# Forming the low bf16 parts of two node tables on POOL, block by block, instead of on DVE by sets of seven

## The diff under test

The copy that makes the second part and the subtraction that makes the third leave DVE's end of a set (`split_step` in layer 0, two lines of `end_dve` for the send pass) and become two POOL instructions per block in `project`, with the semaphores `second` and `split`. POOL waits until DVE has written the block's `rest`; DVE waits, before it writes the same block's `rest` in the next set, until POOL has formed both parts. The three parts of the table for the MLP's other half (`q_table`) stay on DVE.

```diff
-def project(nc, c, tag, products, take_act, take_dve, end_dve=None, store=None):
+def project(nc, c, tag, products, take_act, take_dve, end_dve=None, store=None, table=None, width=0):
...
                         if take_act is not None:

                             dve.wait_ge(s.kept, i * SET + (p + 1 + SET))
+                            dve.wait_ge(s.split, i * SET + (p + 1))
...
+            @block.gpsimd
+            def _(pool):
+                if table is not None:
+                    pool.sem_inc(s.split, SET)
+
+                    def body(i, is_last):
+                        for p in range(SET):
+                            block = bass.ds(i * SET + p, 1)
+                            rest = s.rest[:, p:p + 1, 0:width]
+
+                            pool.wait_ge(s.taken, i * SET + (p + 1 + SET))
+                            nc.gpsimd.tensor_copy(table[:, block, 1, :], rest).then_inc(s.second, 1)
+                            pool.wait_ge(s.second, i * SET + (p + 1))
+                            nc.gpsimd.tensor_tensor(table[:, block, 2, :], rest, table[:, block, 1, :],
+                                                    ALU.subtract).then_inc(s.split, 1)
+
+                    run(pool, None, body)
+                    pool.wait_ge(s.split, (last + 2) * SET)
...
-def split_step(s, dve, i, table, width):
-
-    v = s.nc.vector
-    blocks = bass.ds(i * SET, SET)
-    rest = s.rest[:, :, 0:width]
-    dve.wait_ge(s.taken, i * SET + 2 * SET)
-    v.tensor_copy(table[:, blocks, 1, :], rest).then_inc(s.step, 1)
-    dve.wait_ge(s.step, i * 2 + 1)
-    v.tensor_tensor(table[:, blocks, 2, :], rest, table[:, blocks, 1, :], ALU.subtract).then_inc(s.step, 1)
-    dve.wait_ge(s.step, i * 2 + 2)
...
-    project(nc, c, "0", products, take_act, take_dve, end_dve, store)
+    project(nc, c, "0", products, take_act, take_dve, None, store, table, 2 * d)
...
         v.tensor_copy(q_table[:, blocks, 0, :], keep).then_inc(s.step, 1)
-        v.tensor_copy(x_table[:, blocks, 1, :], rest).then_inc(s.step, 1)
-        dve.wait_ge(s.step, i * 6 + 1)
+        dve.wait_ge(s.step, i * 4 + 1)
         v.tensor_tensor(keep, keep, q_table[:, blocks, 0, :], ALU.subtract).then_inc(s.step, 1)
-        dve.wait_ge(s.step, i * 6 + 2)
-        v.tensor_tensor(x_table[:, blocks, 2, :], rest, x_table[:, blocks, 1, :], ALU.subtract).then_inc(s.step, 1)
...
-    project(nc, c, "1", products, take_act, take_dve, end_dve)
+    project(nc, c, "1", products, take_act, take_dve, end_dve, None, x_table, W)
```

More of the change, by code:

```diff
@@ L793, in project @@
         s.keep = s.sb("keep", [P, SET, d])
-        (copied, turned, turned_copied, projected, s.kept, s.taken, s.biased, s.step, out0, out1) = s.sems(
-            "copied turned turned_copied projected kept taken biased step out0 out1")
+        (copied, turned, turned_copied, projected, s.kept, s.taken, s.biased, s.step, s.second, s.split,
+         out0, out1) = s.sems(
+            "copied turned turned_copied projected kept taken biased step second split out0 out1")
         s.out = (out0, out1)
@@ L970, in take_dve @@
         nc.vector.tensor_tensor(s.keep[:, p, :], s.keep[:, p, :], c.bias_f[:, :], ALU.add).then_inc(s.biased, 1)
-    def end_dve(s, dve, i):
-        split_step(s, dve, i, table, 2 * d)
     def store(s, sp, i, a, b):
         return sp.dma_start(c.tab_b.rearrange("(b p) n -> p b n", p=P)[:, bass.ds(i * SET + a, b - a), :], s.keep[:, a:b, :])
-    project(nc, c, "0", products, take_act, take_dve, end_dve, store)
+    project(nc, c, "0", products, take_act, take_dve, None, store, table, 2 * d)
 def load_blocks(eng, c, key, at, ahead, regs):
@@ L1339, in end_dve @@
         blocks = bass.ds(i * SET, SET)
-        rest, keep = s.rest[:, :, 0:W], s.keep[:, :, 0:hid]
+        keep = s.keep[:, :, 0:hid]
         dve.wait_ge(s.taken, i * SET + 2 * SET)
         v.tensor_copy(q_table[:, blocks, 0, :], keep).then_inc(s.step, 1)
-        v.tensor_copy(x_table[:, blocks, 1, :], rest).then_inc(s.step, 1)
-        dve.wait_ge(s.step, i * 6 + 1)
+        dve.wait_ge(s.step, i * 4 + 1)
         v.tensor_tensor(keep, keep, q_table[:, blocks, 0, :], ALU.subtract).then_inc(s.step, 1)
-        dve.wait_ge(s.step, i * 6 + 2)
-        v.tensor_tensor(x_table[:, blocks, 2, :], rest, x_table[:, blocks, 1, :], ALU.subtract).then_inc(s.step, 1)
-        dve.wait_ge(s.step, i * 6 + 4)
+        dve.wait_ge(s.step, i * 4 + 2)
         v.tensor_copy(q_table[:, blocks, 1, :], keep).then_inc(s.step, 1)
-        dve.wait_ge(s.step, i * 6 + 5)
+        dve.wait_ge(s.step, i * 4 + 3)
         v.tensor_tensor(q_table[:, blocks, 2, :], keep, q_table[:, blocks, 1, :], ALU.subtract).then_inc(s.step, 1)
-        dve.wait_ge(s.step, i * 6 + 6)
-    project(nc, c, "1", products, take_act, take_dve, end_dve)
+        dve.wait_ge(s.step, i * 4 + 4)
+    project(nc, c, "1", products, take_act, take_dve, end_dve, None, x_table, W)
 def send_pass(nc, c):
```

## What the kernel has to compute

```python
h = jnp.maximum(_layernorm(x), 0.0)
x = x + layer0(h, edge_index, edge_attr_70, ...)
h = jnp.maximum(_layernorm(x), 0.0)
x = x + layer1(h, edge_index, ...)

# layer0
ni, nj = x[src], x[tgt]
f = elu(concatenate([ni, nj, ni - nj, edge_attr[:, :65]]) @ Wf + bf) * mask
q, k = ni @ Wq, f @ Wk
a = tanh(q * k * scale @ Wa)
...
aggr = segment_sum(exp(a) / exp(segment_sum(a, src))[src] * f, src)
return (x + aggr) @ Wu + bu

# layer1
h = gelu(concatenate([x[row], x[col]]) @ mlp_w1 + mlp_b1)
edge_weight = sigmoid(h @ mlp_w2 + mlp_b2)
...
out = segment_sum((x @ conv_w)[row_f] * norm[:, None], col_f)
return out + conv_b
```

## Where the time went without the edit

| what | value |
|---|---|
| time, median of 3 runs | 8489.23 us (8488.8 to 8491.29) |
| profiled execution: time, span | 8488.29 us, 8486.5 us |
| PE busy | 5755.5 us, 68% |
| DVE busy | 5380.3 us, 63% |
| ACT busy | 4049.5 us, 48% |
| POOL busy | 6113.6 us, 72% |
| mean granted TensorE clock | 0.742 of full speed |

### Its profile

How to read it: one execution, slowest core, us unless ns; L and a number is a source line. 1 busy time by engine, 2 the same in 40 slices (tenths; PEclk the granted TensorE clock), 3 DMA queues, 4 the chain that set the end, 5 groups by cost and what they waited for, 6 DMA issues and landing times. The chain is left out here.

```text
span 8486.5 us, 205978 instructions
## 1 busy us (share of the span) xinstructions
PE 5755.5 (68%) x47384; PEld 4835.4 (57%) x47385; DVE 5380.3 (63%) x17135; ACT 4049.5 (48%) x12298; POOL 6113.6 (72%) x6748
## 2 busy tenths in 40 slices
PE   2777777777478887878864555554444578778887
PEld 2666666666366666666653444444444466657776
DVE  7666666666688888888875222222222477778888
ACT  4222222222377777777752222222222355558887
POOL 2777777777377777777762777777777766669998
PEclk9555555555699999999986555555555688989999
DMA  4222222222263333333340222222222233338887
GB/s 161 83 83 83 83 83 83 83 83 83 68 199 108 108 107 107 108 107 108 107 84 31 80 79 79 79 80 79 79 80 80 77 71 72 71 82 208 208 207 196
DMA packets 896744, 860.16 MB, mean 101 GB/s; under 512 B 351029, under 2 KB 750452, under 8 KB 896694
## 3 DMA queue, kind: packets, MB, share of 16 engines
q1 hardware_dynamic: 705928, 470.55, 21.7%
q0 software_dynamic: 184384, 386.29, 14.4%
q10 hardware_dynamic: 6382, 2.74, 0.1%
HBM read 529.46 MB, written 329.66 MB: 101 GB/s over the span
## 5 line engine op out<-in xcount | busy, mean ns | idle before, releaser
L1386 POOL DMA_INDIRECT rows_by_target<-send_msg,send_want x1660 | 1594.1, 960 | 651.7 <-issue 505.1
L1077 POOL DMA_INDIRECT layer_bt<-table_b,layer_row x1660 | 1567.4, 944 | 626.1 <-issue 488.7
L647 POOL DMA_INDIRECT rows_by_source<-sort_edge,sort_row_i x1612 | 1544.8, 958 | 644.4 <-issue 487.6
L1450 PE MATMUL send_ps_x<-lut_x,send_hot_t 128*128 x4980 | 871.5, 365 | 1034.4 <-ACT send_msg L1411 1022.5
L1450 PEld LDWEIGHTS send_ps_x<-lut_x,send_hot_t 128*128 128x128 bf16 x4980 | 648.5, 130 | 1213.1 <-issue 1142.7
L1430 DVE COPY send_msg<-send_ps_x 128x384 f32<-128x384 f32 x415 | 231.2, 557 | 1554.5 <-DMA rows_by_target<-send_msg,send_want 1554.5
L1236 PE MATMUL layer_ps_ag<-lut,layer_hot_t 128*128 x4980 | 840.2, 276 | 363.7 <-DVE layer_prod L1168 362.0
L1815 POOL TENSOR_SCALAR target_hot<-iota,target_dest,target_weight 128x128 f32<-128x128 f32 x902 | 777.3, 869 | 108.7 <-DVE target_weight L1903 102.2
L1403 ACT ACTIVATE send_hot_t<-send_ps_hot 128x512 bf16<-128x512 bf16 x415 | 247.8, 597 | 1192.2 <-PE send_ps_hot L999 1192.2
L1543 POOL TENSOR_SCALAR weights_hot<-iota,weights_row 128x128 bf16<-128x128 f32 x902 | 585.9, 663 | 293.5 <-DMA weights_row<-rows_by_target 286.8
L569 PE MATMUL sort_ps_attr<-ident,sort_raw 128*65 128x128 f32 x1612 | 414.7, 408 | 533.2 <-ACT sort_attr_t L615 524.2
(11 more groups left out here) (240 smaller groups left out, 13912.9 us busy)
## 6 DMA issues: line engine op xcount, KB each, us to landing
target_msg<-rows_by_target SPq DMA_DIRECT2D x451, 256.0 KB, 3.8
layer_row<-rows_by_source SPq DMA_DIRECT2D x415, 268.0 KB
weights_row<-rows_by_target SPq DMA_DIRECT2D x451, 136.0 KB, 2.6
target_line<-sources_by_target SPq DMA_DIRECT2D x451, 128.0 KB, 3.4
sort_raw<-edge_attr SPq DMA_DIRECT2D x402, 140.0 KB
rows_by_target<-fill_d SPq DMA_DIRECT2D x97, 392.0 KB, 12.6
layer_bt<-table_b,layer_row POOLq DMA_INDIRECT x1660
rows_by_target<-send_msg,send_want POOLq DMA_INDIRECT x1660, 2.4
```

The source lines that it names most:

```text
L647: nc.gpsimd.indirect_dma_start(c.rows_s[:, :], bass.IndirectOffsetOnAxis(row_i[:, q, 0, j:j + 1], 0), edge[:, q, j, :], None).then_inc(edg ...
L1077: nc.gpsimd.indirect_dma_start(bt[:, q, j, :], None, c.tab_b[0:pl.n, :], bass.IndirectOffsetOnAxis(row_i[:, q, j, DST:DST + 1], 0)).then_i ...
L1386: nc.gpsimd.indirect_dma_start(c.rows_d[:, :], bass.IndirectOffsetOnAxis(want[:, q, j:j + 1], 0), msg[:, q, j, :], None).then_inc(sent[q], 16)
L1450: last = t_.matmul(ps_x[t][:, j, 0:W], hot_t[:, t, j * P:(j + 1) * P], c.lut_x[:, bass.ds(blocks[j // UNIT[0]] * (3 * W) + k * W, W)], sta ...
```

## On the chip

About level: a run takes 0.15% more time than it did.

| | before | after |
|---|---|---|
| time, median of 20 runs each | 8489.02 us (8485.7 to 8492.89) | 8501.82 us (8499.28 to 8504.89) |
| profiled execution: span | 8486.5 us | 8499.6 us |
| DVE busy | 5380.3 us | 5343.6 us |
| POOL busy | 6113.6 us | 6233.3 us |
| mean granted TensorE clock | 0.742 | 0.739 |

The kernel became slower by 12.8 us: the ratio of after to before is 1.0015, with a 95% interval of 1.0008 to 1.0022. In the two traces POOL's three passes of indirect DMAs serve as milestones: sort (L647), layer (L1077, after L1083) and send (L1386, after L1389). The first fence is the view of a source line of the kernel before, the second that of the kernel after: count, duration in ns (least/median/most), first and last start in us.

What follows compares the result with a forecast made beforehand. DVE paced both stages; POOL would pace layer 0's (-5 to +5 us), and the send table's would save 11 to 17 us, less TensorE's turn through ScalarE and POOL's instruction starts: about 6 us saved, 8483 us, between 8470 and 8496.

Steps and rivals of the forecast that it cites:

- The step that failed: Long edge passes around the two table stages: untouched, so at most these stages move; no change of time allowed for the passes.
- The sum of the touched stages: Layer 0's and the send table's stages together: likeliest about 6 us saved, 0.07%.
- Layer 0's table: Layer 0's stage: 49 POOL blocks of 1.13 to 1.33 us, 55 to 65 us against 59.8, so -5 to +5 us.
- The send table: Send table's stage: DVE's set shrinks from 9.52 to about 7.0 us, 11 to 17 us saved if nothing else appears.
- The rival named: Both stages: fixed cost of about 0.4 us per POOL operation, stages 78 and 69 us, about 8510 us; chance of slower 0.05.

## Looking back

### Why the prediction was wrong

**The main cause.** 8483 us was predicted, between 8470 and 8496, and 8501.82 measured. The kernel became 12.8 us slower because the layer pass, a long pass over the edges that has no edit, got slower: its 1660 indirect DMAs each take 954 ns of POOL instead of 944. POOL's busy time in them rose from 1567.4 to 1584.4 us, so 17.0 us of the 19.6 us that the pass grew are their own length. What lengthens them is that POOL has executed copies and two-operand subtractions in the stage before. With both tables left on DVE and just one copy and one subtraction executed on POOL into a tile that nobody reads, the layer pass had 953 and, with the pair moved by one place, 951 ns, and that second kernel took 8509.43 us against 8497.00. With two semaphore increments in place of the pair it had 944 ns. POOL's loop with its waits but without the two operations gave 944 ns too. One copy, one subtraction and two copies gave 946, 944 and 945 ns. So of the combinations tried only a copy followed by a subtraction did it, and neither the place of the pair nor the added program explains it. Two subtractions were not tried, so that it takes both kinds is not shown.

**The step that failed.** The prediction said that the long edge passes were untouched, "so at most these stages move". The passes' instructions were untouched, but POOL's time for them was not: a term that the prediction put at nothing measured 19.6 us. POOL paces the layer pass: of 2094.5 us it is busy in indirect DMAs for 1584.4, and most of the rest are gaps of 0.30 us between them in which it waits for nothing. A change of 10 ns in one of them is therefore paid 1660 times, which is twice what the two stages gave.

**The sum of the touched stages held.** It was forecast at about 6 us saved; the two stretches between the passes came to +1.2 and -9.3 us, 8.1 us saved.

- *Layer 0's table.* A POOL block of 256 columns was put at 1.13 to 1.33 us, with POOL as the new pace and -5 to +5 us for the stage. Measured: 1.30 us in the middle, DVE waiting 15.2 us for POOL, +1.2 us. The parts of that sum were off: the copy, estimated from an iota at 0.28 us, took 0.39, the subtraction 0.67 to 0.77 instead of 0.55, and the gaps, allowed 0.3 to 0.5 us, were shorter.
- *The send table.* 11 to 17 us were forecast, less something for waits. A set in the middle went from 9.52 to 7.66 us instead of the 7.0 that DVE's remaining work would have allowed, and POOL ended 4 us behind DVE after the last set. That left 9.3 us.

**The rival named.** The way to a slower kernel was seen in a fixed cost of 0.4 us for each POOL operation, which would make the blocks 1.6 and 1.4 us long and the time about 8510 us. The measured time lies nearer to that, but for another reason: the blocks took 1.30 us in layer 0's stage and 1.1 us (7.66 us for seven) in the send table's.

**The halves taken alone.** With only the send table's parts on POOL the kernel took 8485.08 us against 8497.63, ratio 0.9986 (0.9976 to 0.9995), and the layer pass had 945 ns. With only layer 0's parts on POOL it took 8530.85 us against 8497.63, and both passes that follow were slow: the layer pass at 957 ns, the send pass at 971 instead of 960. So the loss of the change is the layer 0 half's, and in the full change the send half does more than its 9.3 us: with it the send pass is back at 960 ns.

**What stays open.** Why a copy and a subtraction leave POOL slower at indirect DMAs where a copy, a subtraction or two copies do not, what ends that state, and why 49 of each cost 10 ns where one of each costs 7, both against the sort pass, the unchanged pass ahead of both stages. Why the send pass was slow only where layer 0's parts alone were on POOL was not tried either.

### What to carry to other kernels

When work is given to an idle engine, compare the mean duration of that engine's unchanged instructions later in the program, above all where it paces a long pass: 10 ns on each of 1660 indirect DMAs outweighed all that the two stages gave. Take each half of a change that acts in two stages by itself, since here one half gained 0.14% and the other lost 0.40%, which does not add up to the 0.15% that the whole lost. When series drift, an unchanged pass of the same trace is a better yardstick than the total time.

### What the hardware showed that was not expected

Indirect DMAs on POOL have a lasting length of their own that depends on what POOL executed before: on average 944 to 946 ns in the layer pass without the pair, 951 to 957 with it. It lasts through the pass: of the five stretches of 300 us from 2700 to 4200 us each holds 241 of them before the change and 239 after. A mean alone would not show it: in the last pass the mean of POOL's 902 TENSOR_SCALAR instructions moved from 869 to 875 ns in the changed kernel, and also with the loop and its waits only, without the pair, while their least stayed at 782 to 786. In the layer pass the least moved too, 938 to 941 ns without the pair and 946 to 951 with it. The Trainium skill, page "Perfetto Trace Analysis", section "DMA Instruction — SWDGE (GPSIMD)", says that the profiler ends such an instruction when the last of the POOL cores that serve it has written its descriptors, not when the data has moved. By that, the 10 ns would lie ahead of that point, in POOL and not in the transfer; no run here shows which part of the instruction grew.

DVE and POOL slowed each other in the two stages. These rows of the changed kernel's timeline (start, duration) are from the send table's stage, POOL's first and then DVE's. DVE runs its subtractions over two SBUF tiles in its first two rows and reads PSUM in the third:

```profile
4556.41 0.74 POOL L905 CAST lut_x<-project_rest 128x192 f32 x1
...
4557.83 0.74 POOL L905 CAST lut_x<-project_rest 128x192 f32 x1
...
4559.24 0.34 POOL L905 CAST lut_x<-project_rest 128x192 f32 x1
```

```profile
4556.16 0.79 DVE L1350 TENSOR_TENSOR project_keep<-project_keep,lut_q 128x448 f32<-128x448 f32 x1
...
4557.66 0.71 DVE L1354 TENSOR_TENSOR lut_q<-project_keep,lut_q 128x448 f32 x1
...
4559.24 0.21 DVE L1340 TENSOR_TENSOR project_keep<-project_ps_n,bias 128x64 f32<-128x64 f32 x1
```

POOL's copy of 192 columns takes 0.74 us beside DVE's subtractions and 0.34 us beside its PSUM reads; DVE's subtraction at L1350, 0.61 us on average in the kernel before, takes 0.79. In layer 0's stage DVE's addition of the bias, both operands in SBUF, went from 279 to 364 ns on average. The Trainium skill, page "GPSIMD Engine Reference", section "Key points", says that POOL shares its SBUF interfaces with DVE and that DVE instructions contend with it when they have two SBUF inputs or run in a 2-port performance mode. For two inputs the trace agrees, by the durations above. A DVE copy with one input lengthens POOL's work as well: beside the one at L1348, which starts at 4548.17, POOL's copy at 4548.19 takes 0.54 us. Whether that copy runs in such a mode no run here shows.
